# Linear attention's key and value biases moved into PSUM by an identity matmul, with a shorter chain around it, in a two-layer transformer kernel on eight cores

## The chip, the cores and the metric

The kernel runs as one program on the 8 NeuronCores of one Trainium2 chip, in two dies of four (cores 0 to 3 and 4 to 7). The metric is the device time of the slowest core, in microseconds (us); lower is better. Each core computes its own 256 output tokens and exchanges nothing with the others.

## What is computed

Two transformer layers on x of shape (2, 1024, 256). Each layer is `x = x + ga * attention(h)` and then `x = x + gb * experts(h)`, with `h = layernorm(x) * (1 + c) + s`, where shifts, scales and gates come from a small conditioning product. Layer 0 has softmax attention with 16 heads and 32 experts of width 96, of which each token weighs 8. Layer 1 has linear attention and 8 experts of width 128 (2 per token) with a shared expert of width 512:

```python
Q = elu(x @ wq.T + bq) + 1          # per head of 16
K = elu(x @ wk.T + bk) + 1
V = x @ wv.T + bv
KV = einsum('bhsd,bhse->bhde', K, V)
out = einsum('bhsd,bhde->bhse', Q, KV) / (einsum('bhsd,bhd->bhs', Q, K.sum(-2)) + 1e-8)
attention = out @ wo.T + bo
# experts of layer 1
combine = renormalised top 2 of softmax(x @ w_gate)
y = sum over e of combine[e] * (silu(x @ g_e) * (x @ u_e)) @ d_e  +  (silu(x @ g_s) * (x @ u_s)) @ d_s
```

## The kernel before

A core holds the 1024 tokens of its batch element, rolled so that its own 256 come first: 8 tiles of 128 tokens (`NT`), in 2 chunks of 4 tiles (`CT`); its own are 2 tiles (`NO`). Keys and values are needed of all 8 tiles, queries and output of 2. Matrix products that need precision are done as three fp16 products (high by high, low by high, high by low halves), so a norm's output exists as `hT` (f32), `hhi` and `hlo`. The order of work is written out by hand for each engine, and the engines meet in semaphores (`wait_ge`, `then_inc`); each engine works through its own list strictly in order.

*First expert layer* (`experts(0, ...)`): for each of two chunks 24 steps, one for 128 columns of expert width (`NF0 = 24`). Per step TensorE does gate and up products (12 matmuls) and, two steps late, the down products (12 of 256 columns); ScalarE a silu (line 677) and a cast (line 670), VectorE three products (lines 1506, 1418, 1524). In the second chunk the weights of the routing come by broadcast DMAs on SP (line 392), three steps ahead (`AHEAD`). Between the steps of the second chunk the next layer's attention starts for the four tiles of the first chunk (`next_layer`): norm, transposes, keys and values (`keys_values`), queries, and their features.

*Second chunk's tiles* come after the last step, since they need the second chunk's expert output. Their part of the program is the stretch that the change touches. They are two pieces, (2, 1) and (2, 2), of two tiles each:
- VectorE (`add_experts`, lines 1421 to 1442) multiplies the down products by the gate (`gated`, line 1427), adds them to x (`added`, line 1433), takes statistics (lines 1190, 1193), normalises (`xhat`, line 1217), applies scale and shift to transposed tiles (line 1326), makes low halves (line 1336), adds the bias to keys and values out of PSUM (`keys_values`, lines 1395, 1397), and makes the key features `min(exp(k), 1) + max(k, 0)` (lines 1403, 1404).
- ScalarE takes square roots (line 537), makes high halves (line 529) and exp of the keys (line 654). A change of function set puts an ACT_TABLE_LOAD in front.
- TensorE (lines 1133 to 1171) transposes (line 742), multiplies keys and values (line 985, 6 matmuls of 512 columns a tile), sums key-value products over all tiles (`keys_values_sum`, line 1003, f32, two a tile; the trace has two records for each f32 matmul), and the numerators (line 1153), output transposes (line 1159) and output projection (line 1165). `keep_clock` (line 818) is work without use that fills waits: 16, 4, 4 and later 12 matmuls.
- SP loads `wo1` and `bo1` (line 396) when all down products are done, since they overlay the first layer's weights; POOL then multiplies them by the gate and adds the bias to x (lines 495 to 500).

*Second expert layer* (`experts(1, ...)`): 12 steps for 256 tokens, the four of the shared expert first. Router logits are a TensorE product (line 898), subtracted from their maximum on VectorE (line 1347); ScalarE's exp (`router_exp`, line 593) stands behind the silu of step 1; VectorE makes the weights (lines 1359 to 1389), TensorE transposes them (line 937).

```python
            for k in range(2):
                keys_values_sum(0, k)
            pe.wait_ge(hlo_ready, halves_before(2, 1) + KT)
            keys_values(CT, 4)
            norm_tr(2, 2)
            keys_values(CT + 1, 5)
            keep_clock(W1[:, 0, 0, :], 2, 4)
```

## Time and profile before

| | |
|---|---|
| median of 3 runs | 545.01 us (543.16 to 545.12) |
| profiled execution, its own time | 544.51 us |
| span of its slowest core (core 4) | 542.5 us |
| spans of the 8 cores | 538.4 to 542.5 us |
| TensorE (PE) busy on core 4 | 508.6 us, 94% |
| VectorE (DVE) | 364.2 us, 67% |
| ScalarE (ACT) | 262.5 us, 48% |
| GpSimd (POOL) | 170.6 us, 31% |

The span is from the first to the last instruction of one core; the execution's time adds about 2 us around the slowest span. Busy shares are averages over stages that differ: the first two thirds are softmax attention and the first expert layer, and the stretch at hand is some 34 us near the end. "Granted clock" is TensorE's clock as a share of 2.4 GHz; it has two levels, 1.00 and 0.50. In a timeline a row that merges several instructions has their count behind an x, and in brackets the idle time of the engine before it and what ended the wait.

### The profile page before, as it was taken

To read this page: it belongs to the slowest core of one execution; us is meant where nothing else is said; L and a number is where in the kernel's file an instruction comes from. 1 tells how busy PE (TensorE), PEld (TensorE's weight loads), DVE (VectorE), ACT (ScalarE), POOL (GpSimd) and SP (SyncE) were. 2 spreads that over 40 slices of the span, in tenths; PEclk is the share of its full clock that TensorE was granted. 3 is DMA by queue.
4 is the path that set the end of the run, shared out by engine and by line. 5 is a ranking of instruction groups with operands and counts; after the bars stand their busy time and mean duration, and the time that the engine had idled before them with its cause. 6 is when DMAs were issued, how large, how long until landed. Compare 5 with 4: busy or idle time off the path is not lost.

```text
span 542.5 us, 7901 instructions; the slowest of 8 cores (538.4 to 542.5 us)
## 1 busy us (share of the span) xinstructions
PE 508.6 (94%) x2945; PEld 238.0 (44%) x2945; DVE 364.2 (67%) x614; ACT 262.5 (48%) x484; POOL 170.6 (31%) x295
## 2 busy tenths in 40 slices
PE   8889999999999999988999999999999999987896
PEld 4323222222222222531455666656565565645574
DVE  4678898888889997355555368676664555584554
ACT  3523677776777767387422142532442163322531
POOL 4502950000000355849992039993000000020000
PEclk9989999999999999999999999999999999988899
DMA  5753645300000030313331003224322122000000
GB/s 158 210 145 90 145 99 156 78 0 2 0 2 3 5 118 1 117 60 116 120 118 62 1 0 117 70 106 103 79 62 62 52 60 68 10 30 0 2 1 19
DMA packets 15733, 35.89 MB, mean 66 GB/s; under 512 B 3966, under 2 KB 5726, under 8 KB 15468
## 3 DMA queue, kind: packets, MB, share of 16 engines
q1 hardware_dynamic: 11376, 17.49, 12.8%
q0 software_dynamic: 3584, 17.29, 9.8%
q10 hardware_dynamic: 736, 0.62, 0.5%
q8 instruction: 23, 0.38, 0.3%
q14 instruction: 14, 0.11, 0.1%
HBM read 28.62 MB, written 0.33 MB: 53 GB/s over the span
## 4 chain that ended last, share of the span: by engine, by line
PE 73%; DVE 14%; ACT 6%; DMA 3%; issue 2%; ACTq 1%; SPq 0%; DVEq 0%
PE psum L1033 24%; PE psum L1106 11%; PE psum L879 10%; PE psum L865 10%; DVE mpart L1255 6%; PE psum L793 5%; PE psum L889 3%; ACT shared L631 2%; DMA x<-in_x 2%; PE psum L985 1%; PE psum L748 1%; PE psum L1056 1%; DVE arena L1247 1%; ACT arena L578 1%; DVE st L1190 1%
## 5 line engine op out<-in xcount | busy, mean ns | idle before, releaser
L1255 DVE TENSOR_REDUCE mpart<-psum 128x2 f16<-128x1024 f32 x128 | 150.2, 1218 | 19.9 <-PE psum L793 18.9
L631 ACT ACTIVATE shared<-psum 128x512 f32<-128x512 f32 x256 | 132.8, 604 | 48.9 <-PE psum L865 48.8
L1033 PE MATMUL psum<-arena 128*128 128x512 f16 (+1 forms) x720 | 154.4, 361 | 1.2 <-DVE shared L1506 0.7
L677 ACT ACTIVATE shared<-psum 128x512 f32<-128x512 f32 (+1 forms) x60 | 33.2, 554 | 141.5 <-PE psum L1033 141.3
L1506 DVE TENSOR_TENSOR shared<-psum,shared 128x512 f32<-128x512 f32 (+1 forms) x56 | 36.6, 653 | 95.0 <-PE psum L1033 91.5
L1033 PEld LDWEIGHTS psum<-arena 128*128 128x128 f16 x720 | 70.6, 99 | 61.7 <-issue 1.7
L865 PE MATMUL psum<-arena 97*128 97x512 f16 x256 | 82.3, 386 | 9.7 <-ACT shared L631 8.9
L470 POOL CAST arena<-stage 128x256 f16<-128x256 f32 x114 | 41.9, 414 | 149.9 <-PE psum L879 118.2
L1106 PE MATMUL psum<-arena,shared 128*128 128x256 f16 x648 | 80.6, 273 | 1.1 <-DVE shared L1418 0.9
L474 POOL TENSOR_TENSOR arena<-stage,arena 128x256 f16<-128x256 f32 x114 | 78.0, 714 | 1.6
L1106 PEld LDWEIGHTS psum<-arena,shared 128*128 128x128 f16 x648 | 62.3, 98 | 20.2 <-DVE shared L1418 2.1
L879 PE MATMUL psum<-shared,arena 128*32 128x512 f32 x512 | 68.2, 604 | 0.1
L865 PEld LDWEIGHTS psum<-arena 97*128 97x128 f16 x256 | 19.8, 97 | 77.6 <-ACT shared L631 56.7
L793 PE MATMUL psum<-arena 32*128 32x512 f16 x256 | 49.7, 389 | 2.5 <-DVE mpart L1255 1.2
L1418 DVE TENSOR_TENSOR shared<-arena,shared 128x512 f16<-128x512 f32 (+1 forms) x60 | 42.4, 707 | 1.9 <-ACT shared L670 1.9
L670 ACT ACTIVATE shared<-arena 128x512 f16<-128x512 f32 (+1 forms) x60 | 34.8, 579 | 5.5 <-DVE arena L1524 5.5
L793 PEld LDWEIGHTS psum<-arena 32*128 32x128 f16 x256 | 11.9, 91 | 57.8 <-DVE mpart L1255 31.0
L495 POOL TENSOR_TENSOR arena<-arena,gate 128x256 f32<-128x256 f32 x2 | 1.9, 945 | 105.4 <-DMA arena<-in_bo 105.4
L818 PE MATMUL psum<-arena 128*128 128x512 f16 (+1 forms) x79 | 21.5, 417 | 1.4 <-DVE arena L1184 1.4
L1524 DVE TENSOR_TENSOR arena<-psum,shared 128x512 f32<-128x512 f32 (+1 forms) x32 | 19.7, 615 | 0.5 <-PE psum L1056 0.5
L1524 DVE TENSOR_TENSOR arena<-onehot,shared 128x512 f32<-128x512 f32 x24 | 16.4, 684 | 1.3 <-DMA onehot<-routing_d 1.3
L879 PEld LDWEIGHTS psum<-shared,arena 128*32 128x32 f32 x512 | 10.1, 108 | 15.5 <-ACT shared L631 11.8
(172 smaller groups left out, 405.9 us busy)
## 6 DMA issues: line engine op xcount, KB each, us to landing
stage<-in_w_moe POOLq DMA_DIRECT2D x19, 768.0 KB, 5.2
arena<-arena SPq DMA_DIRECT2D x48, 128.0 KB, 2.7
onehot<-routing_d SPq DMA_DIRECT2D x16, 192.0 KB, 3.1
onehot<-routing_d SPq DMA_DIRECT2D x16, 128.0 KB, 3.0
arena<-in_wmod SPq DMA_DIRECT2D x1, 1536.0 KB, 13.2
arena<-in_wmod SPq DMA_DIRECT2D x1, 1024.0 KB, 7.5
onehot<-routing_d SPq DMA_DIRECT2D x16, 64.0 KB, 2.9
onehot<-in_onehot POOLq DMA_DIRECT2D x1, 768.0 KB, 7.9
```

Source lines behind the costliest of these rows:

```text
L470: ins = v.tensor_copy(w_h[:, k, o], src[:, k, o])
L474: ins = v.tensor_tensor(w_l[:, k, o], src[:, k, o], w_h[:, k, o], ALU.subtract)
L631: nc.scalar.activation(probs[:, r % 2, i, :], bank[score_slot(h, r, i) % 3], ACT.Exp, scale=DH ** -0.5).then_inc(exp_done, 1)
L793: ins = mm(ps[:, o * CH:(o + 1) * CH], srcq[rows, g, 0, q * CH + t * P:q * CH + (t + 1) * P], srck[rows, g, 0, kh * CH:(kh + 1) * CH], sta ...
L865: mm(bank[slot % 3], kst[0:97, g, i, r * P:(r + 1) * P], qst[0:97, g, i, q * CH:(q + 1) * CH], start=True, stop=True).then_inc(s_ready, 1)
L879: ins = mm(bank[3][32 * i:32 * i + 32, :], vals[:, r, c:c + 32], probs[:, r % 2, i, :], start=(r == 0), stop=(r == NT - 1))
L1033: ins = mm(bank[b][:, 0:w], W[:, j, wh, o:o + P], h[:, k, cols], start=(n == 0), stop=(n == len(terms) - 1))
L1106: ins = mm(bank[t // 2][:, (t % 2) * D:(t % 2 + 1) * D], act_h[:, tau % 4, t * P:(t + 1) * P], W[:, jw, wh, 2 * D:3 * D], start=(j == 0 an ...
L1255: v.tensor_reduce(mpart[:, h % 2, kh, t * HG + 2 * j:t * HG + 2 * j + 2], ps.rearrange("p (o s) -> p o s", o=2), AX.X, ALU.max).then_inc(m ...
L1418: v.tensor_tensor(alo[:, tau % 4, 0:w], wgu[:, tau % 2, 0:w], ahi[:, tau % 4, 0:w], ALU.subtract).then_inc(s["a_ready"], 1)
L1506: v.tensor_tensor(gu[:, e, 0:w], bank[4][:, 0:w], sil[:, e, 0:w], ALU.mult).then_inc(s["u_read"], 1)
L1524: v.tensor_tensor(wgu[:, e, 0:w], weight, gu[:, e, 0:w], ALU.mult).then_inc(s["wgu_done"], 1)
```

## The change

- **Biases by matmul.** Before the products of the last four tiles, TensorE writes the biases into four PSUM banks (4, 5, 2, 3) as identity times `bkv`, in f32, and the products add to that. These 4 matmuls stand where 16 of `keep_clock` stood. VectorE's bias additions for these tiles go.
- **Keys and values out of PSUM.** ScalarE takes exp straight from PSUM and copies the values to SBUF; VectorE combines from PSUM. The pieces are tiles 0 and 1, then 2, then 3. A dummy exp loads the table ahead of the last high halves.
- **Sums by tile.** `keys_values_sum` runs over the same pieces; of 4 and 4 `keep_clock` matmuls 3 are left, after the first piece. Numerators go by half (hh) first, each half waiting for its own block of the sum, into banks 6 and 7.
- **VectorE's end of the chunk.** The second sum moves behind the normalisations of piece (2, 1); the memset of ones goes to step 9 of the second chunk. Piece (2, 2) is transposed into other columns of banks 6 and 7. ScalarE's square root of (2, 2) stands between the two high halves of (2, 1).
- **Output weights.** `wo1` and `bo1` are loaded on SP ahead of step 12's broadcast of the second chunk, after a wait for the down products of step 5; POOL's work on them follows.
- **Last norm.** Statistics of each of the two tiles right after its residual.
- **Router.** Exp stands in front of `experts(1, ...)`, ahead of silu 0.

```diff
+                if j == WO_AT:
+                    sp.wait_ge(moe[0]["down_done"], NF0 + W0_BELOW)
+                    for dst, s_ in ((wo1[:, :, :], a["wo1"]), (bo1, a["bo1"])):
+                        sp.dma_start(dst, s_).then_inc(ld_l1, 16)
...
-            sp.wait_ge(moe[0]["down_done"], NC * NF0)
-            for dst, s_ in ((wo1[:, :, :], a["wo1"]), (bo1, a["bo1"])):
-                sp.dma_start(dst, s_).then_inc(ld_l1, 16)
...
-                    if l == 1 and tau == 1:
-                        router_exp(2, E1, NO)
...
             norm_sd(2, 1)
+            high_halves(2, 1, (0,))
             norm_sd(2, 2)
-            high_halves(2, 1)
+            high_halves(2, 1, (1,))
+
+            nc.scalar.activation(red[:, 0, 0:1], eps[:, :], ACT.Exp)
             high_halves(2, 2)
-            for k in range(2):
-                key_exp(1, k)
+            for t, n in ((0, 2), (2, 1), (3, 1)):
+                act.wait_ge(kvps_ready, CT + t + n)
+                nc.scalar.activation(tmpb[:, t * D:(t + n) * D].rearrange("p (t d) -> p t d", t=n),
+                                     kv_psum(t, n)[:, :, 0:D], ACT.Exp).then_inc(ek_ready, 1)
+                nc.scalar.activation(kv1[:, t:t + n, D:KVW].rearrange("p t (h e) -> p t h e", h=2)[:, :, :, 0:P],
+                                     kv_psum(t, n)[:, :, D:2 * D].rearrange("p t (h e) -> p t h e", h=2),
+                                     ACT.Copy).then_inc(v1_ready, 1)
...
             high_halves(3, 0)
+            router_exp(2, E1, NO)
             experts(1, NF1, 1, OWN)
...
+            def biases(b):
+                mm(bank[b], ident[:, :], bkv[:, :], start=True, stop=False)
...
-            keep_clock(W1[:, 0, 0, :], 6, 16)
+            pe.wait_ge(ld_bkv, 16)
+            pe.wait_ge(moe[0]["a_ready"], NC * NF0)
+            for t in range(CT):
+                biases(KV_BANK[t])
+            pe.wait_ge(q_ready, KT)
...
+            for done, (n0, n1) in enumerate(((CT, CT + 2), (CT + 2, CT + 3), (CT + 3, CT + 4))):
+                pe.wait_ge(k_ready, 2 + done + 1)
+                keys_values_sum(n0, n1)
+                if done == 0:
+                    keep_clock(W1[:, 0, 0, :], 6, 3)
+            for hh in range(2):
+                pe.wait_ge(kvb_ready, hh + 1)
+                for n in range(NO):
+                    ins = mm(bank[6 + n][:, hh * D:hh * D + 136], qT[:, hh, n * P:(n + 1) * P], kvb[:, hh, :],
...
+                        gated(1)
+                        xhat(2, 1)
+                        dve.wait_ge(s["y_read"], c * ct // 2 + 2)
+                        added(1)
+                        dve.wait_ge(x_new, 2 * NT)
+                        stats(2, 2)
...
+            for done, (t, n) in enumerate(((0, 2), (2, 1), (3, 1))):
+                place = tmpb[:, t * D:(t + n) * D].rearrange("p (t d) -> p t d", t=n)
+                dve.wait_ge(ek_ready, 2 + done + 1)
+                step(v.tensor_scalar(place, place, 1.0, None, ALU.min))
+                dve.wait_ge(v1_ready, done + 1)
+                v.scalar_tensor_tensor(kv1[:, t:t + n, 0:D], kv_psum(t, n)[:, :, 0:D], 0.0, place, ALU.max,
+                                       ALU.add).then_inc(k_ready, 1)
...
+                dve.wait_ge(x_new, 2 * NT + n + 1)
+                last = v.bn_stats(st6[:, n, :], x[:, n, :])
```

The first place is VectorE at the end of the second chunk (L1427 gated product, L1433 sum, L1217 normalisation). Before:

```order
L1427 TENSOR_TENSOR arena<-psum,gate 128x512
L1433 TENSOR_TENSOR x<-arena,x 128x512 [waits y_read0]
L1551 MEMSET arena 128x4x2
L1215 RECIPROCAL rs<-sd 128x2 [waits ln_sd,dve_self]
L1217 TENSOR_SCALAR arena<-x,mv,rs 128x256 [waits dve_self]
L1217 TENSOR_SCALAR arena<-x,mv,rs 128x256
L1190 BN_STATS st<-x 128x6 [waits x_new]
```

and with the change (L1459, L1465 and L1249 are the same three):

```order
L1459 TENSOR_TENSOR arena<-psum,gate 128x512
L1247 RECIPROCAL rs<-sd 128x2 [waits ln_sd]
L1249 TENSOR_SCALAR arena<-x,mv,rs 128x256 [waits dve_self]
L1249 TENSOR_SCALAR arena<-x,mv,rs 128x256
L1465 TENSOR_TENSOR x<-arena,x 128x512 [waits y_read0]
L1222 BN_STATS st<-x 128x6 [waits x_new]
```

The second sum has moved from ahead of the normalisations to behind them, and the memset is gone from there.

The second place is TensorE from the products of tiles 2 and 3 (L985) over the sums (L1003) and `keep_clock` (L818) to the numerators (L1153). Before:

```order
L818 MATMUL psum<-arena 128x512 x4
L985 MATMUL psum<-arena 128x512 [waits hlo_ready]
L985 MATMUL psum<-arena 128x512 x11
L1003 MATMUL psum<-arena 128x129 [waits k_ready]
L1003 MATMUL psum<-arena 128x129 x3
L818 MATMUL psum<-arena 128x512 x4
L1003 MATMUL psum<-arena 128x129 [waits k_ready]
L1003 MATMUL psum<-arena 128x129 x3
L1153 MATMUL psum<-arena,wsel 128x136 [waits q_ready,kvb_ready]
L1153 MATMUL psum<-arena,wsel 128x136 x3
```

and with the change (L1012, L1029, L841 and L1184 in turn):

```order
L1012 MATMUL psum<-arena 128x512 [waits hlo_ready]
L1012 MATMUL psum<-arena 128x512 x11
L1029 MATMUL psum<-arena 128x129 [waits k_ready]
L1029 MATMUL psum<-arena 128x129 x3
L841 MATMUL psum<-arena 128x512 x3
L1029 MATMUL psum<-arena 128x129 [waits k_ready]
L1029 MATMUL psum<-arena 128x129
L1029 MATMUL psum<-arena 128x129 [waits k_ready]
L1029 MATMUL psum<-arena 128x129
L1184 MATMUL psum<-arena,wsel 128x136 [waits kvb_ready]
L1184 MATMUL psum<-arena,wsel 128x136
L1184 MATMUL psum<-arena,wsel 128x136 [waits kvb_ready]
```

The four fill-in matmuls ahead of tiles 2 and 3 are gone, the second piece of the sums is two with a wait each, and the first numerators wait for one `kvb_ready` only.

The third place is ScalarE from the last high halves (L529) into the second expert layer (L677 silu, L670 cast, L593 the router's exp). Before:

```order
L529 ACTIVATE arena<-psum,mod 128x256 [waits h32_ready,tr_done]
L677 ACT_TABLE_LOAD
L677 ACTIVATE shared<-psum 128x256 [waits g_ready1] x2
L670 ACTIVATE shared<-arena 128x256 [waits wgu_done1]
L593 ACT_TABLE_LOAD
L593 ACTIVATE prob<-prob 128x2x8 [waits lgs_ready]
L677 ACT_TABLE_LOAD [waits wgu_done1]
L677 ACTIVATE shared<-psum 128x256 [waits g_ready1]
L670 ACTIVATE shared<-arena 128x256 [waits wgu_done1]
```

and with the change (L545, L693, L686 and L609 in turn):

```order
L545 ACTIVATE arena<-psum,mod 128x256 [waits h32_ready,tr_done]
L609 ACT_TABLE_LOAD
L609 ACTIVATE prob<-prob 128x2x8 [waits lgs_ready]
L693 ACT_TABLE_LOAD
L693 ACTIVATE shared<-psum 128x256 [waits g_ready1] x2
L686 ACTIVATE shared<-arena 128x256 [waits wgu_done1]
L693 ACTIVATE shared<-psum 128x256 [waits wgu_done1,g_ready1]
L686 ACTIVATE shared<-arena 128x256 [waits wgu_done1]
```

The exp has moved ahead of both first silus, and one of the two silu table loads is gone.

## Rows read from the trace of the kernel before

**Rows 1.** Span and mean granted clock of two cores.

```profile
core 1: 542.1 us, clock 0.987
...
core 4: 542.5 us, clock 0.987
```

**Rows 2.** The page's chain that ended last, by engine.

```profile
PE 73%; DVE 14%; ACT 6%; DMA 3%; issue 2%; ACTq 1%; SPq 0%; DVEq 0%
```

**Rows 3.** Core 4's engines in one step: busy us (count), granted clock, DMA share, GB/s.

```profile
core 4: us, PE busy (x) PEld busy (x) DVE busy (x) ACT busy (x) POOL busy (x), PEclk, DMA share, GB/s
457.11:461.01 3.90, 3.90 (x27) 2.33 (x25) 1.89 (x3) 1.11 (x2) 0.00 (x0) 1.00 0.24 73
```

**Rows 4.** Timeline of TensorE, core 0: start, us, engine, line, names, count, idle before.

```profile
473.53 3.62 PE L818 MATMUL psum<-arena 128*128 128x512 f16 x16
479.67 0.66 PE L742 MATMUL psum<-ident,arena 128*128 128x128 f32 x4 [2.52 <-DVE arena L1217]
...
482.84 1.47 PE L985 MATMUL psum<-arena 128*128 128x512 f16 x6 [0.73 <-DVE arena L1336]
...
486.93 2.76 PE L985 MATMUL psum<-arena 128*128 128x512 f16 x12
...
492.64 1.16 PE L1003 MATMUL psum<-arena 128*128 128x129 f32 x8 [1.16 <-DVE arena L1404]
...
497.52 1.89 PE L1165 MATMUL psum<-arena,wsel 128*128 128x256 f32 x8
...
504.13 1.03 PE L898 MATMUL psum<-gw,arena 128*128 128x8 f32 x8 [1.18 <-DVE arena L1326]
505.02 5.76 PE L1033 MATMUL psum<-arena 128*128 128x256 f16 x36
...
514.40 0.28 PE L937 MATMUL psum<-idb,prob 128*24 128x128 bf16 x2 [1.03 <-DVE prob L1384]
```

**Rows 5.** Timeline of TensorE, core 4.

```profile
479.57 0.66 PE L742 MATMUL psum<-ident,arena 128*128 128x128 f32 x4 [2.49 <-DVE arena L1217]
...
498.37 3.41 PE L1165 MATMUL psum<-arena,wsel 128*128 128x256 f32 x8
...
506.50 1.03 PE L898 MATMUL psum<-gw,arena 128*128 128x8 f32 x8 [1.18 <-DVE arena L1326]
```

**Rows 6.** TensorE of core 4 in two stretches: busy us (count), granted clock, DMA.

```profile
481.00:484.25 3.25, 3.25 (x14) 0.50 0.00 0
498.00:501.25 3.25, 3.25 (x9) 0.50 0.00 0
```

**Rows 7.** Timeline of VectorE, core 0.

```profile
474.60 0.69 DVE L1433 TENSOR_TENSOR x<-arena,x 128x512 f32<-128x512 f32 x1
...
477.04 1.11 DVE L1433 TENSOR_TENSOR x<-arena,x 128x512 f32<-128x512 f32 x1
...
478.41 1.20 DVE L1217 TENSOR_SCALAR arena<-x,mv,rs 128x256 f32<-128x256 f32 x2
...
482.89 0.73 DVE L1217 TENSOR_SCALAR arena<-x,mv,rs 128x256 f32<-128x256 f32 x2
...
485.09 0.99 DVE L1326 TENSOR_SCALAR arena<-psum,mod 128x256 f32<-128x256 f32 x2
486.11 0.76 DVE L1336 TENSOR_TENSOR arena<-arena 128x256 f16<-128x256 f32 x2
...
493.71 0.29 DVE L1571 TENSOR_TENSOR arena<-psum,bd 128x128 f32<-128x128 f32 x1 [1.13 <-PE psum L1003]
```

**Rows 8.** Timeline of POOL, core 0.

```profile
476.88 1.85 POOL L495 TENSOR_TENSOR arena<-arena,gate 128x256 f32<-128x256 f32 x2 [105.40 <-DMA arena<-in_bo]
```

**Rows 9.** Timeline of ScalarE, core 0.

```profile
505.87 0.38 ACT L677 ACTIVATE shared<-psum 128x256 f32<-128x256 f32 x1 [0.38 <-PE psum L1033]
...
508.76 1.28 ACT L593 ACT_TABLE_LOAD   x1
510.06 0.21 ACT L593 ACTIVATE prob<-prob 128x16 f32<-128x16 f32 x1
```

More of the change, by code:

```diff
@@ L57 @@
 AHEAD = 3
-BKV_AT = 7
+BKV_AT, WO_AT, ONES_AT = 7, 12, 9
 BESIDE = (2, 4, 5, 6, 8, 9, 10, 12, 13, 14)
@@ L125, in build @@
         assert O_L1 + 17408 + 2 * 136 * 4 <= O_W1
+        W0_BELOW = -(-(O_L1 + 7168) // (2 * WT * 2))
+        KV1_BELOW = -(-O_L1 // (2 * WT * 2))
+        assert W0_BELOW <= WO_AT - AHEAD and KV1_BELOW <= ONES_AT - 2
         x = sb("x", [P, NT, D])
@@ L251, in build @@
             sem("q_ready"))
+        v1_ready = sem("v1_ready")
         kvb_ps, kvb_ready, num_ready, o_ready, otr_done, oT_ready, xb_ready = (
@@ L279, in tr_bank, with tr_out @@
             if n == 2:
-                return (6, 2, 6)[c] + k
+                return 6 + k
             return 2 * c + k
+        def tr_out(n, c, k):
+            at = NO * P if (n, c) == (2, 2) else 0
+            return bank[tr_bank(n, c, k)][:, at:at + tiles(n, c) * P]
         def score_slot(h, r, i):
@@ L741, in norm_tr @@
                         m = first_tile(n, c) + t
-                        ins = nc.tensor.transpose(bank[tr_bank(n, c, k)][:, t * P:(t + 1) * P],
+                        ins = nc.tensor.transpose(tr_out(n, c, k)[:, t * P:(t + 1) * P],
                                                   xh[:, m // CT, m % CT, k * P:(k + 1) * P], ident[:, :])
@@ L985, in keys_values @@
                     ins = mm(bank[b], h[:, k, n * P:(n + 1) * P], W1[:, NF1 + k, wh, 0:2 * D],
-                             start=(o == 0), stop=(o == len(terms1) - 1))
+                             start=(n < CT and o == 0), stop=(o == len(terms1) - 1))
                 ins.then_inc(kvps_ready, 1)
@@ L995, in queries, with keys_values_sum @@
                 ins.then_inc(qps_ready, 1)
-            def keys_values_sum(c, k):
-                pe.wait_ge(k_ready, 2 * c + k + 1)
-                for n in range(c * CT + 2 * k, c * CT + 2 * k + 2):
+            def keys_values_sum(n0, n1):
+                for n in range(n0, n1):
                     for hh in range(2):
@@ L1464, in next_layer @@
                         step(v.memset(kv0[:, :, D + P:KVW:P + 1], 1.0))
+                    if j == ONES_AT:
+                        dve.wait_ge(s["down_done"], nf + KV1_BELOW)
+                        step(v.memset(kv1[:, :, D + P:KVW:P + 1], 1.0))
                     if KV2 <= j < KV2 + CT:
@@ L1549, in _ @@
             experts(0, NF0, NC, CH)
-            step(v.memset(kv1[:, :, D + P:KVW:P + 1], 1.0))
-            xhat(2, 1)
-            dve.wait_ge(x_new, 2 * NT)
-            stats(2, 2)
             modulated(2, 1)
@@ L1588, in _ @@
                 v.tensor_tensor(x[:, n, :], bank[6 + n % 2][:, 0:D], x[:, n, :], ALU.add).then_inc(x_new, 1)
-            dve.wait_ge(x_new, 2 * NT + NO)
-            stats(3, 0)
+                dve.wait_ge(x_new, 2 * NT + n + 1)
+                last = v.bn_stats(st6[:, n, :], x[:, n, :])
+            step(last)
+            for n in range(NO):
+                last = v.bn_aggr(mv[:, n, :], st6[:, n, :])
+            last.then_inc(ln_var, 1)
             xhat(3, 0)
```

72 lines of the change are left out of this document (29 added, 43 removed).

## The prediction

> **What bounds the kernel now.** I read the span and clock of each core first: the slowest core, 4, takes 542.5 us, and core 1 takes 542.1 [rows 1]. Then the chain that ended last: TensorE holds 73% of it, VectorE 14%, ScalarE 6% [rows 2], so the kernel is bound by TensorE except where TensorE depends on a chain through the other two. A step in the second chunk of the first expert layer takes 3.90 us and holds 3.90 of TensorE, 1.89 of VectorE and 1.11 of ScalarE [rows 3]; small work put on VectorE, POOL or a DMA queue there is hidden. The stretch that changes comes after it: the second layer's attention, from the last down projection to the logits of its router. There the engines wait for each other, so I read the timelines. On core 0 the first transposes start at 479.67 and the logits at 504.13: 24.46 us [rows 4]. Core 4 goes from 479.57 to 506.50: 26.93 [rows 5]. The 2.47 between them is the clock: core 4 shows a granted clock of 0.50 (1.2 of 2.4 GHz) at 481 and again at 498 [rows 6], and its output projection takes 3.41 us where core 0's takes 1.89 [rows 4, 5]. So I make the sum on core 0, and treat the clock apart.
>
> **Up to the first transposes.** VectorE runs gated product 0, its sum (0.69), statistics, gated product 1, its sum (477.04, 1.11 us), a memset, a reciprocal and the two normalisations (478.41, 1.20 us) [rows 7]. Two edits act. The second sum moves behind the normalisations and the memset into the chunk's 10th step. And POOL's four operations on the output weights and bias, which ran from 476.88 [rows 8] over both slow VectorE rows, move into the chunk with their loads: without them the same forms take 0.69 and 0.73 [rows 7]. So the reciprocal starts where the second sum did, 477.0, the normalisations run 477.16 to 477.89, and the transposes start at 477.94: 1.73 earlier. TensorE does not hold this up: its 16 fp16 fill-in matmuls (3.62 us) become 4 f32 ones of 512 columns, and 4 f32 ones of 256 columns take 1.89 less a tail that overlaps, 1.7 [rows 4], so 3.4 us, until 476.95. Were VectorE still hindered, 0.9 of the 1.73 would be lost.
>
> The Trainium skill (TensorE: Matmul & The Clock Gate, Part 4: PE-mode transpose) says that transposes don't count as busy for the clock gate, and (HAM oscillation) that gaps in TensorE's work bring the clock down. That speaks against dropping fill-in matmuls between transposes; as a rival it is (a).
>
> **Up to the first new key and value matmuls.** Behind the normalisations VectorE has the moved sum (0.69), statistics of the two last tiles (about 1.0), two modulations (0.99) and two low halves (0.76) [rows 7]: the low halves are ready at 481.3. ScalarE's square root of the last tiles now stands between its two high halves of the pair before; it is short and its statistics are done by then. The matmuls begin at 481.35, before at 482.84 [rows 4]. Saved so far 1.49: of the 1.73, 0.24 goes back.
>
> **Up to tiles 2 and 3.** 4.09 us before (482.84 to 486.93 [rows 4]). Without the two bias additions that stood ahead of them, VectorE's modulations start when the transposes allow it, and the low halves are ready at 484.95, with TensorE idle some 0.5 where it had fill-ins. So 3.63; saved 1.95.
>
> **Up to the end of the key-value sums.** Before, 486.93 to 493.71, where VectorE first reads them: 6.78, with TensorE idle 1.16 ahead of the last sums [rows 4, 7]. The chain was additions, exp, minimum and combination over two tiles. Now the bias is in PSUM, exp reads PSUM, and the pieces are 2, 1 and 1 tiles. Of the last tile, whose matmuls end at 487.6: exp and copy on ScalarE, each like the 256 column activation of 0.38 [rows 9]; minimum, at most half of 0.73; combination, at most the 0.69 of 512 columns [rows 7]: ready at 488.8 to 489.2. TensorE meanwhile has four of the sums (8 records, 1.16 [rows 4], 0.94 without the tail), 3 fill-ins (16 took 3.62, so 0.65) and one more tile (0.5), and starts the last at 489.65. So TensorE sets the end: 484.98 to 490.26, 5.28 us, saved 3.45 so far. The exp's table load (1.28 [rows 9]) comes by the dummy exp at 480.5, where ScalarE waits anyway; were it late, it would cost up to that.
>
> **Up to the logits.** The numerator matmuls in another order let VectorE start 0.1 earlier. One of two statistics is hidden behind the second residual: about 0.3, since one is like one normalisation, half of 0.73. Saved 3.85.
>
> **The router's exp.** Before, ScalarE loaded exp's table at 508.76 and silu's again after it, between silus 1 and 2, and the router's weights kept TensorE waiting 1.03 [rows 4, 9]. Now exp comes before silu 0: the logits are read about 505.6, exp 0.21 and the load 1.28 [rows 9] put silu 0 at 507.1 instead of 505.87, and its product at 508.0. The first 18 of the 36 matmuls (5.76 us [rows 4]) keep TensorE until 507.9, so it waits about 0.1, at the full clock about 0.9. The weights then come after VectorE's own work, about 513.7 instead of 514.4; at the full clock the gain is about 0.4. I take 0.65. Bounds: loses 0.6 if the late silu is passed on, gains 1.03 if the wait goes.
>
> The Trainium skill (ScalarE: Activation LUTs, What ACT_TABLE_LOAD costs) adds about 1.4 us of drain to each load. Here the exp starts 0.02 after the end of its load [rows 9], which speaks against it; by the page silu 0 would come at least 1.4 later again and this edit would lose a microsecond.
>
> **Edits at nothing.** The two loads in the chunk stand on SP ahead of a broadcast that is asked for three steps of 3.90 [rows 3] early; the wait that they add is for a down projection already done. POOL is idle there. If this cover failed, one step would slip by under 1 us.
>
> **Sum.** 1.73 - 0.24 + 0.46 + 1.50 + 0.1 + 0.3 + 0.65 = 4.5 us, the same on every core. Core 1 goes from 542.1 to 537.6, core 4 to 538.0 with its low stretches and 535.6 without. The slowest is then at 537.6 to 538.0 instead of 542.5. Of the profiled execution's own 544.51 that leaves about 539.8. It lies 0.5 below the median of the runs (545.01), so I put **540.2 us** against that. A measurement can tell about 0.5% (2.7 us) from no change: the bound of faster and same.
>
> **The rivals.** (a) *The clock falls instead* (slower). Fill-ins of 16, 4 and 4 matmuls become 0, 0 and 3. Of its work between 477.9 and 490.1 TensorE has some 10.6 us at the full level (by [rows 4]: 24 matmuls of 512 columns 5.2, 32 records of sums 3.8, transposes and fill-ins 1.6). Each microsecond of it at 0.50 costs one more; beyond 4.5 us the kernel is slower, and with nearly all of it low it takes 549. For it: core 4 fell after 2.49 us of nothing [rows 5, 6]. Against: that gap shrinks to 1.0, the bias matmuls fill the time before it, and core 0 came through its longer gaps with the output projection at full speed [rows 4]. Chance 0.04. (b) *The clock stays up more*: the gaps of 2.5 and 1.16 go, so that the cores that pay 2.47 no longer do, and the slowest of eight falls further: 1.5 more, 538.7. Chance 0.22. (c) *The gain comes in part*: ScalarE, which now holds exp and copy of each piece in its queue, is late for the combination, and the late silu 0 is passed on. With 0.65 turned into -0.6 and half of the 1.50 lost: 542.2. Chance 0.12. (d) *VectorE stays slow* in the sum and the normalisations although POOL is gone (0.9 less), besides (c) in part: 542.8, no change by the bound. Chance 0.07. The forecast has 0.55.
>
> **How the numbers follow.** The forecast's own range is 539.2 to 541.2. With most of (b) below and (c) above, the range is 538.3 to 542.4; (a), (d) and the outer parts of (b) and (c) are left out, under 2 in 10. Faster: forecast, (b) and three quarters of (c), 0.86; same: the rest of (c) and (d), 0.10; slower: (a), 0.04.
>
> **What would show it.** At the full level, first transposes to logits 24.46 - (3.85 - 1.73) = 22.3 us; VectorE's second sum at 0.69 and normalisations at 0.73 with POOL idle; no idle TensorE ahead of the last two pieces of the sums; one load between the router's exp and silu 0 and none after it; less than 1.03 of waiting for the router's weights. Wrong would be a wait for ek_ready or v1_ready ahead of the last sums, or 0.50 between 478 and 490.

## The result and the profile after

| | before | with the change |
|---|---|---|
| median of four executions | 545.01 us (543.16 to 545.12) | 540.06 us (539.37 to 568.77) |
| ratio of times | 1 | 0.9909, 95% interval 0.9887 to 0.9931 |
| slowest span in the profiled execution | 542.5 us | 537.9 us |
| time of the profiled execution | 544.51 us | 539.94 us |

Faster by 0.9%, or 4.95 us, which is clear of no change. Executions in which one die ran longer at a lower clock, such as one of the four with the change (568.77 us, which the median counts) and all three of no_dummy below, are left out of every ratio and comparison of whole times here. The spans and clocks of the cores, as in [rows 1]:

```profile
core 2: 537.9 us, clock 0.985
...
core 5: 533.0 us, clock 0.995
```

The slowest core is 2, the fastest 5. Core 5 ran the changed stretch at the full clock level, so its timeline answers to [rows 4]. TensorE's (L1132 last down projection, L1008 biases, L765 transposes, L1012 keys and values, L1029 sums, L841 fill-ins, L1197 output projection, L921 logits, L1059 expert products, L960 router transposes):

```profile
470.62 1.48 PE L1132 MATMUL psum<-arena,shared 128*128 128x256 f16 x12 [0.51 <-DVE shared L1450]
471.94 3.60 PE L1008 MATMUL psum<-stage,ident 128*128 128x512 f32 x8
476.34 0.63 PE L765 MATMUL psum<-ident,arena 128*128 128x128 f32 x4 [0.80 <-DVE arena L1249]
...
479.59 1.47 PE L1012 MATMUL psum<-arena 128*128 128x512 f16 x6 [0.84 <-DVE arena L1368]
...
483.38 2.76 PE L1012 MATMUL psum<-arena 128*128 128x512 f16 x12 [0.59 <-DVE arena L1368]
485.99 1.05 PE L1029 MATMUL psum<-arena 128*128 128x129 f32 x8
486.88 0.81 PE L841 MATMUL psum<-arena 128*128 128x512 f16 x3
487.52 1.06 PE L1029 MATMUL psum<-arena 128*128 128x129 f32 x8
...
492.19 1.89 PE L1197 MATMUL psum<-arena,wsel 128*128 128x256 f32 x8
...
498.48 1.03 PE L921 MATMUL psum<-gw,arena 128*128 128x8 f32 x8 [1.18 <-DVE arena L1358]
...
502.39 2.25 PE L1059 MATMUL psum<-arena 128*128 128x256 f16 x18 [0.90 <-DVE arena L1548]
...
507.52 0.28 PE L960 MATMUL psum<-idb,prob 128*24 128x128 bf16 x2 [0.92 <-DVE prob L1416]
```

From the last down projection (470.62) to the first transposes it is 5.72 us, before 7.46 (472.21 to 479.67); from there to the logits 22.14, before 24.46 [rows 4]. All bias matmuls fit into the time in which VectorE prepares: TensorE still idles 0.80 behind them (each of the 4 is noted as two records). Ahead of L1029 at 485.99 and 487.52 no idle is noted: TensorE and not the chain sets the end of the sums. It waits 0.90 for VectorE's first product in the second expert layer (502.39) and 0.92 for the router's weights (507.52).

VectorE on core 5, the rows that answer to [rows 7] (L1249 normalisations, L1465 second sum, L1358 modulations, L1601 combination, L1608 first reading of the sums):

```profile
475.45 0.74 DVE L1249 TENSOR_SCALAR arena<-x,mv,rs 128x256 f32<-128x256 f32 x2
476.11 0.68 DVE L1465 TENSOR_TENSOR x<-arena,x 128x512 f32<-128x512 f32 x1
...
477.78 0.96 DVE L1358 TENSOR_SCALAR arena<-psum,mod 128x256 f32<-128x256 f32 x2
...
486.95 0.42 DVE L1601 SCALAR_TENSOR_TENSOR arena<-psum,arena 128x256 f32<-128x256 f32 x1
488.49 0.29 DVE L1608 TENSOR_TENSOR arena<-psum,bd 128x128 f32<-128x128 f32 x1 [1.12 <-PE psum L1029]
```

The normalisations are at 0.74 (1.20 before) and the moved sum at 0.68 (1.11). The last combination starts at 486.95 and is ready at 487.37, 0.15 ahead of TensorE's row of sums at 487.52; the row holds the sums of tiles 2 and 3, and only its second half needs this combination.

ScalarE on core 5, as [rows 9]:

```profile
478.97 1.28 ACT L729 ACT_TABLE_LOAD   x1
...
498.56 1.28 ACT L609 ACT_TABLE_LOAD   x1
499.96 0.21 ACT L609 ACTIVATE prob<-prob 128x16 f32<-128x16 f32 x1
500.19 1.28 ACT L693 ACT_TABLE_LOAD   x1
501.49 0.66 ACT L693 ACTIVATE shared<-psum 128x256 f32<-128x256 f32 x2
```

The dummy exp's table load (478.97) ends at 480.25, when ScalarE has nothing to do until the transposes of the last tiles. Behind the last norm there is one load for the router's exp and one for the silus, both ahead of silu 0 at 501.49; the row holds silus 0 and 1, one right behind the other.

Core 2 had the lower clock level in two places, in the output projection, as core 4 before [rows 5, 6], and behind the logits. Its output projection and its first expert products:

```profile
494.85 3.39 PE L1197 MATMUL psum<-arena,wsel 128*128 128x256 f32 x8
...
503.53 5.90 PE L1059 MATMUL psum<-arena 128*128 128x256 f16 x36
```

and the granted clock (third column from the end) over parts of both:

```profile
494.40:497.60 3.20, 3.20 (x9) 0.51 0.00 0
504.70:507.80 3.10, 3.00 (x15) 0.50 0.00 0
```

### The profile page after: what moved, and what is told of

Read it like the earlier page. It is cut to its first block, busy times and chain, and to the rows that moved or that the text cites. A ratio compares the mean times of both kernels' runs of the same rounds, so it can differ in the third digit from the quotient of the medians.

```text
span 537.9 us, 7872 instructions; the slowest of 8 cores (533.0 to 537.9 us)
## 1 busy us (share of the span) xinstructions
PE 506.9 (94%) x2932; PEld 237.0 (44%) x2932; DVE 361.9 (67%) x608; ACT 262.9 (49%) x488; POOL 169.9 (32%) x295
## 3 DMA queue, kind: packets, MB, share of 16 engines
q0 software_dynamic: 3584, 17.29, 10.4%
## 4 chain that ended last, share of the span: by engine, by line
PE 76%; DVE 15%; ACT 5%; issue 2%; DMA 2%; ACTq 1%; DVEq 0%
PE psum L1059 25%; PE psum L1132 12%; PE psum L902 10%; PE psum L888 10%; DVE mpart L1287 6%; PE psum L816 5%; PE psum L912 3%; ACT shared L647 2%; PE psum L1012 2%; PE psum L771 1%; PE psum L1082 1%; DMA x<-in_x 1%; DVE st L1222 1%; DVE arena L1279 1%; PE psum L841 1%
## 5 line engine op out<-in xcount | busy, mean ns | idle before, releaser
L1059 PE MATMUL psum<-arena 128*128 128x512 f16 (+1 forms) x720 | 154.2, 361 | 0.8 <-DVE shared L1546 0.7
L693 ACT ACTIVATE shared<-psum 128x512 f32<-128x512 f32 (+1 forms) x60 | 33.2, 554 | 142.1 <-PE psum L1059 141.9
L1059 PEld LDWEIGHTS psum<-arena 128*128 128x128 f16 x720 | 70.5, 99 | 61.1 <-issue 1.7
L1132 PE MATMUL psum<-arena,shared 128*128 128x256 f16 x648 | 80.6, 273 | 1.1 <-DVE shared L1450 0.9
L1132 PEld LDWEIGHTS psum<-arena,shared 128*128 128x128 f16 x648 | 62.3, 98 | 20.2 <-DVE shared L1450 2.1
L888 PEld LDWEIGHTS psum<-arena 97*128 97x128 f16 x256 | 19.8, 97 | 77.6 <-ACT shared L647 56.7
L686 ACT ACTIVATE shared<-arena 128x512 f16<-128x512 f32 (+1 forms) x60 | 34.8, 579 | 5.6 <-DVE arena L1564 5.6
L841 PE MATMUL psum<-arena 128*128 128x512 f16 (+1 forms) x58 | 16.6, 429 | 1.4 <-DVE arena L1216 1.4
L902 PEld LDWEIGHTS psum<-shared,arena 128*32 128x32 f32 x512 | 10.1, 108 | 15.5 <-ACT shared L647 11.8
L912 PE MATMUL psum<-wsel,arena 128*128 128x256 f32 x64 | 15.3, 382 | 0.6 <-DVE arena L1342 0.6
```

Of the source, the lines that this page charges most:

```text
L888: mm(bank[slot % 3], kst[0:97, g, i, r * P:(r + 1) * P], qst[0:97, g, i, q * CH:(q + 1) * CH], start=True, stop=True).then_inc(s_ready, 1)
L902: ins = mm(bank[3][32 * i:32 * i + 32, :], vals[:, r, c:c + 32], probs[:, r % 2, i, :], start=(r == 0), stop=(r == NT - 1))
L1059: ins = mm(bank[b][:, 0:w], W[:, j, wh, o:o + P], h[:, k, cols], start=(n == 0), stop=(n == len(terms) - 1))
L1132: ins = mm(bank[t // 2][:, (t % 2) * D:(t % 2 + 1) * D], act_h[:, tau % 4, t * P:(t + 1) * P], W[:, jw, wh, 2 * D:3 * D], start=(j == 0 an ...
```

## The experiments

The timeline is compared by four parts. At the full clock B, C and D repeat on all cores of a kernel to 0.01 or 0.02 us, and so does A where POOL does not work beside it; that is far finer than whole times are: **A**, the start of the last down projection to the first transposes on TensorE; **B**, from there to VectorE's first reading of the sums; **C**, from there to the logits; **D**, from the logits to the router's transposes. A range is given where cores differ. "Low" counts the cores of the profile, of eight, with 0.50 in the output projection, which adds 1.6 to 2.3 us to C. The last column is the ratio to the time of the kernel before on the same chip; "-" is where there is none.

| kernel | A | B | C | D | low | ratio |
|---|---|---|---|---|---|---|
| before | 7.03 to 7.46 | 14.04 | 10.42 | 9.39 | 3 | 1 |
| the change | 5.72 | 12.15 | 9.99 | 9.04 | 2 | 0.9909 |
| late_weights | 6.13 to 6.49 | 12.69 | 9.98 | 9.04 | 0 | 0.9911 (0.9881 to 0.9941) |
| exp_late | 5.72 | 12.16 | 9.99 | 9.39 | 3 | 0.9936 (0.9908 to 0.9964) |
| all_but_bias | 5.62 | 14.22 | 10.10 | 9.04 | 4 | - |
| no_fill | 5.71 | 11.72 | 9.99 | 9.04 | 1 | 0.9900 (0.9870 to 0.9930) |
| early_weights_only | 6.57 | 14.05 | 10.41 | 9.39 | 2 | 1.0006 (0.9979 to 1.0034) |
| reorder_only | 6.10 to 6.34 | 14.75 | 10.42 | 9.39 | 1 | - |
| no_dummy | 5.71 | 12.26 | 9.98 | 9.04 | 2 | - |
| no_bias | 5.71 | 12.78 to 13.94 | 9.99 | 9.04 | 0 | - |
| pair_sums | 5.71 | 12.86 | 9.99 | 9.04 | 1 | - |
| hidden_fill | 5.71 | 11.71 | 9.98 | 9.04 | 0 | 0.9848 (0.9812 to 0.9884) |
| after_again | 5.72 | 12.16 | 9.98 | 9.04 | 0 | 0.9911 (0.9889 to 0.9933) |
| hidden_again | 5.71 | 11.72 | 9.98 | 9.04 | 0 | 0.9886 (0.9852 to 0.9921) |

The theory was that of the prediction: the gain is the sum of shortened chains, the same on every core, with the clock on top. The rivals were that the clock makes most of it, that VectorE's slow rows have nothing to do with POOL, and that ScalarE's longer queue or the late silu 0 eats a part. Code is cut at "...".

**late_weights: output weights loaded late again.**

```diff
-                if j == WO_AT:
-                    sp.wait_ge(moe[0]["down_done"], NF0 + W0_BELOW)
-                    for dst, s_ in ((wo1[:, :, :], a["wo1"]), (bo1, a["bo1"])):
...
+            sp.wait_ge(moe[0]["down_done"], NC * NF0)
+            for dst, s_ in ((wo1[:, :, :], a["wo1"]), (bo1, a["bo1"])):
```

> The changed kernel with the loads of wo1 and bo1 put back behind the last down projection. Theory (POOL hinders VectorE where they overlap): the normalisations take about 1.2 instead of 0.74 and the second sum about 1.1 instead of 0.69; last down projection to first transposes 6.2 instead of 5.72, transposes to logits 22.5 instead of 22.14 on cores at the full clock; 540.9 us. Rival (the two slow VectorE rows were slow for another reason): 5.7 and 22.1, 540.1 us.

VectorE's normalisations and moved sum on core 0, and POOL's first row beside them:

```profile
477.92 1.36 DVE L1247 TENSOR_SCALAR arena<-x,mv,rs 128x256 f32<-128x256 f32 x2
479.20 1.21 DVE L1463 TENSOR_TENSOR x<-arena,x 128x512 f32<-128x512 f32 x1
```

```profile
477.68 1.46 POOL L509 TENSOR_TENSOR arena<-arena,gate 128x256 f32<-128x256 f32 x2 [105.85 <-DMA arena<-in_bo]
```

1.36 and 1.21 instead of 0.74 and 0.68, once POOL works beside them: A grew by 0.4 to 0.8, B by 0.54, more than expected. The loads themselves moved too, so they could be the cause as well. VectorE's busy time in two stretches of this core (then the granted clock, the DMA share and GB/s) speaks against that:

```profile
475.50:477.50 2.00, 1.93 (x6) 1.00 0.56 197
477.50:480.45 2.95, 2.88 (x6) 1.00 0.00 0
```

While the DMA engines were 56% busy, VectorE's first sum took its usual 0.69; the slow rows lie where nothing was transferred and POOL worked. That POOL's work is what hinders VectorE is shown here, and from the other side by the next experiment. The whole time, 0.9911, can't be told from the 0.9909 of the change, and the 540.9 us expected lies in its interval too; no core of its profile had the lower level in the output projection.

**early_weights_only: the loads moved on the kernel before, nothing else.**

```diff
+                if j == WO_AT:
+                    sp.wait_ge(moe[0]["down_done"], NF0 + W0_BELOW)
+                    for dst, s_ in ((wo1[:, :, :], a["wo1"]), (bo1, a["bo1"])):
+                        sp.dma_start(dst, s_).then_inc(ld_l1, 16)
...
-            sp.wait_ge(moe[0]["down_done"], NC * NF0)
-            for dst, s_ in ((wo1[:, :, :], a["wo1"]), (bo1, a["bo1"])):
-                sp.dma_start(dst, s_).then_inc(ld_l1, 16)
```

> The kernel before with the loads of wo1 and bo1 moved into the chunk and nothing else. Theory (POOL hinders VectorE): second sum 0.69 instead of 1.11, normalisations 0.74 instead of 1.20, so last down projection to first transposes 6.5 instead of 7.4, and transposes to logits 24.4; 544.1 us. Rival: 7.4 and no change in time.

Core 1, second sum and normalisations:

```profile
479.79 0.69 DVE L1436 TENSOR_TENSOR x<-arena,x 128x512 f32<-128x512 f32 x1
...
480.74 0.74 DVE L1220 TENSOR_SCALAR arena<-x,mv,rs 128x256 f32<-128x256 f32 x2
```

0.69 and 0.74, and A 6.57 on every core: 0.8 to 0.9 less than on seven of the eight cores before (7.35 to 7.46), 0.5 less than on the eighth (7.03), core 6, where the second sum was through before POOL began and took 0.69. The whole time did not move (1.0006, with an interval that holds the expected 0.9983). The profile shows a new place of the lower level: on four cores the clock now fell behind the router's transposes, here on core 1, where six down matmuls take 1.46 instead of 0.83:

```profile
515.71 1.46 PE L1109 MATMUL psum<-arena,shared 128*128 128x256 f16 x6
```

On those four the last part of the program, from the router's transposes on, took 27.0 to 27.1 us instead of 25.5. Fewer falls ahead of it made up for that: from the last down projection to the end the average core took 67.8 us instead of 68.7, so the gain is there. It was lost ahead of the stretch, where the average core began 1.5 us later than before (473.6 to 472.2). The early loads are not shown to cause that: with them too, the average start lies at 472.2 to 473.1 in the other profiles but that of no_dummy.

**reorder_only: VectorE's new order alone, on the kernel before.**

```diff
+                        gated(1)
+                        xhat(2, 1)
+                        dve.wait_ge(s["y_read"], c * ct // 2 + 2)
+                        added(1)
+                        dve.wait_ge(x_new, 2 * NT)
+                        stats(2, 2)
...
-            step(v.memset(kv1[:, :, D + P:KVW:P + 1], 1.0))
-            xhat(2, 1)
-            dve.wait_ge(x_new, 2 * NT)
-            stats(2, 2)
```

> The kernel before with only VectorE's new order at the end of the chunk (second sum behind the normalisations, memset in the chunk, the square root between the high halves), POOL's work where it was. Theory: last down projection to first transposes 6.1 to 6.5 instead of 7.4, transposes to the next matmuls 3.8 instead of 3.17, transposes to logits 25.1 instead of 24.46 at the full clock, so 0.3 to 0.7 less in all. Rival (the sum only changes places): no less in all.

Normalisations and second sum on core 1:

```profile
476.01 1.38 DVE L1219 TENSOR_SCALAR arena<-x,mv,rs 128x256 f32<-128x256 f32 x2
477.31 1.21 DVE L1435 TENSOR_TENSOR x<-arena,x 128x512 f32<-128x512 f32 x1
```

A fell by some 1.1, and B grew by 0.71: both rows, now next to each other, run beside POOL. A plus B was 21.5 before on four of the five cores that were at the full clock there; it is some 21.0 here (0.5 less), 20.6 with early weights alone (0.9 less), and 19.8 with both (all_but_bias, 1.7 less). The two together give more than the sum of the two alone, likely because the normalisations then start earlier and unhindered at once; that reason was not tested.

**all_but_bias: everything but the biases in PSUM with what reads them there, the small pieces and the fewer fill-ins.** On the kernel before: the early loads as above, VectorE's order as above, the router's exp and the statistics as in the change.

```diff
+            router_exp(2, E1, NO)
...
-            dve.wait_ge(x_new, 2 * NT + NO)
-            stats(3, 0)
+                dve.wait_ge(x_new, 2 * NT + n + 1)
+                last = v.bn_stats(st6[:, n, :], x[:, n, :])
```

> The kernel before with all of the change except the biases by matmul, exp and copy out of PSUM, the sums by tile and the fill-ins: early output weights, VectorE's new order, statistics by tile, exp ahead of the silus. Theory (the chain behind the key and value products gives 2.0 of the gain): down to transposes 5.7, transposes to logits 24.2 instead of 22.14 at the full clock, logits to router 9.04; 542.2 us. Rival (most of the gain is the clock that no longer falls): transposes to logits 22.5 at the full clock, with low stretches on most cores.

B 14.22 instead of 12.15: this part of the change gives 2.07, C 0.1. Four of eight cores had the lower level in the output projection, three of them also through the numerators before it. Two executions took 543.3 and 543.4 us, 1.1 more than expected.

**pair_sums and no_fill: what of this is the piece size, what the fill-ins.**

```diff
-            for t, n in ((0, 2), (2, 1), (3, 1)):
+            for t, n in ((0, 2), (2, 2)):
...
-                if done == 0:
-                    keep_clock(W1[:, 0, 0, :], 6, 3)
```

> The changed kernel without the 3 fill-ins and with the last two tiles as one piece. Theory (smaller pieces shorten the chain, 11.72 without fill-ins): transposes to last sums 12.6 to 12.8, TensorE waiting about 1.0 ahead of the last sums. Rival (the piece size does not matter, only the biases): 11.7 to 11.9.

The last sums in TensorE's timeline, core 0:

```profile
488.88 1.16 PE L1029 MATMUL psum<-arena 128*128 128x129 f32 x8 [1.08 <-DVE arena L1599]
```

TensorE waits 1.08 for the combination of two tiles, and B is 12.86. With the pieces of the change and only the fill-ins gone:

```diff
                 keys_values_sum(n0, n1)
-                if done == 0:
-                    keep_clock(W1[:, 0, 0, :], 6, 3)
```

> The changed kernel without the 3 fill-in matmuls between the sums. Theory (TensorE and not the chain sets the end of the sums): the last sums start 0.3 to 0.6 earlier, until the combination of the last tile holds them; transposes to logits 21.6 to 21.8; 539.6 us if the clock stays. Rival (the clock needs them): 0.50 in the output projection on more than 2 of 8 cores, 1.7 us more there, 541 us.

All eight sums in one row, core 1:

```profile
488.82 2.15 PE L1029 MATMUL psum<-arena 128*128 128x129 f32 x16
```

B is 11.72. Both kernels are without the 3 fill-ins, so they compare piece sizes alone. The biases in PSUM, with exp and copy from there and the fill-ins that went, give 14.22 - 12.86 = 1.36, pieces of one tile 12.86 - 11.72 = 1.14, and the 3 fill-ins, which in the change lie in no wait, take 0.43 back: 2.07 together. In this profile one core of eight fell in the output projection, two with the change: no sign that the clock needs them. The whole time, 0.9900, can't be told from the change's 0.9909.

**no_dummy: the table load at the first exp.**

```diff
-            nc.scalar.activation(red[:, 0, 0:1], eps[:, :], ACT.Exp)
```

> The changed kernel without the dummy exp, so that the table is loaded in front of the first exp of keys. Theory: that exp starts 1.3 later, its combination is ready at about the end of the matmuls of tiles 2 and 3, so TensorE waits 0 to 0.3 for it: transposes to last sums 12.15 to 12.4. Rival (the load is on the path): 13.4.

ScalarE on core 1, at the first piece:

```profile
482.30 1.28 ACT L732 ACT_TABLE_LOAD   x1
483.59 0.60 ACT L732 ACTIVATE arena<-psum 128x512 f32<-128x512 f32 x1
```

The load of 1.28 now stands right ahead of the first piece's exp, but only 0.11 of it reaches B: TensorE multiplies tiles 2 and 3 meanwhile.

**no_bias: is the bias matmuls' time needed by the clock?** The kernel leaves the bias of the last four tiles out of its result; only its times count.

```diff
-            for t in range(CT):
-                biases(KV_BANK[t])
...
-                             start=(n < CT and o == 0), stop=(o == len(terms1) - 1))
+                             start=(o == 0), stop=(o == len(terms1) - 1))
```

> The changed kernel without the four bias matmuls; the keys and values of the last four tiles leave the bias out. Theory: last down projection to first transposes stays 5.72, as TensorE idles there anyway, but it now idles 4.3 us, so the granted clock is 0.50 behind the transposes on most cores, which costs 0.7 to 1.7 up to the last sums. Rival (the bias matmuls do nothing for the clock): 12.15 up to the last sums on all cores.

Core 2, transposes and first sums:

```profile
480.27 1.08 PE L765 MATMUL psum<-ident,arena 128*128 128x128 f32 x4 [4.23 <-DVE arena L1247]
481.15 3.65 PE L1029 MATMUL psum<-stage 128*128 128x129 f32 x16
```

and the granted clock there:

```profile
480.30:484.50 4.20, 4.20 (x20) 0.50 0.01 4
```

A is unchanged, but TensorE idled 4.23 us ahead of the transposes, where the change has 0.80, and all eight cores had 0.50 behind them, for longer on some than on others; B grew by 0.63 to 1.79. With the change no core had 0.50 there. So the matmuls that carry the bias also hold the clock, and they cost no time.

**exp_late: the router's exp back behind silu 1.**

```diff
                     if tau >= 1:
                         cast(tau - 1)
+                    if l == 1 and tau == 1:
+                        router_exp(2, E1, NO)
...
-            router_exp(2, E1, NO)
```

> The changed kernel with the router's exp back behind the silu of step 1. Theory: logits to router transposes 9.4 instead of 9.04 at the full clock and 10.3 instead of 9.67 at the lower one, all else unchanged; 540.5 us. Rival (the late first silu eats the gain): 9.0 and 9.7, or less, 540.1 us or less.

D is 9.39 instead of 9.04 at the full level, 10.1 to 10.4 instead of 9.67 at the lower one, as expected. The late first silu does not eat the gain. What was not expected is on cores 1 and 7, where D ran at the full level and the clock fell behind it. Core 1:

```profile
510.13 0.34 PE L961 MATMUL psum<-idb,prob 128*24 128x128 bf16 x2 [1.03 <-DVE prob L1417]
510.40 1.46 PE L1133 MATMUL psum<-arena,shared 128*128 128x256 f16 x6
511.65 2.44 PE L1060 MATMUL psum<-arena 128*128 128x256 f16 x12
```

Six down matmuls take 1.46 instead of 0.83 and 12 expert products 2.44 instead of 1.47. On these cores the rest of the program took 27.2 and 27.3 us instead of 25.5. Over all profiles here, that happened on 9 of 32 cores with the exp behind silu 1 (4 in early_weights_only, 3 in reorder_only, 2 here, none in the kernel before), and on none of 80 with the exp ahead of the silus, where 26.0 was the most. So the router's edit gives more than its 0.35 on some cores, which neither the prediction nor the expectation reckoned with; by what it keeps the clock there is open. The whole time, 0.9936, lies above the 0.9909 of the change, but the intervals overlap.

**hidden_fill and hidden_again: fill-ins only where TensorE waits.**

```diff
-                if done == 0:
-                    keep_clock(W1[:, 0, 0, :], 6, 3)
...
             for n in range(NO):
+                keep_clock(W1[:, 0, 0, :], 2, (3, 1)[n])
                 pe.wait_ge(o_ready, n + 1)
```

> The changed kernel without the 3 fill-ins between the sums, and with 3 and 1 fill-ins ahead of the two pairs of output transposes, where TensorE idles 0.85 and 0.45. Theory: they lie in the wait and cost nothing, and the output projection runs at the full clock on all 8 cores: transposes to logits 21.7 everywhere; 539.4 us. Rival (they end late and delay the transposes, or the clock falls all the same): 21.9 or more, or 23.4 on some cores.

after_again is the change and hidden_again is hidden_fill, both as they were, once more side by side:

> The changed kernel once more, beside the next one. Theory: 5.72, 22.14 and 9.04 in the three parts at the full clock, 0.50 in the output projection on 1 to 3 of 8 cores and behind the logits on 3 to 5; 540.0 us.

> The changed kernel with the 3 fill-ins taken from between the sums and 3 and 1 put into the waits ahead of the output transposes, once more. Theory: 21.70 on every core, no 0.50 in the output projection; 1.0 to 1.8 us less than the changed kernel. Rival (that no core fell was chance): one core or more falls there, and the time is 0.4 less.

Numerators, fill-ins and transposes of the first tile, and the fill-in behind them, on core 1 of hidden_again:

```profile
492.94 1.19 PE L1182 MATMUL psum<-arena,wsel 128*128 128x136 f32 x8 [0.40 <-DVE arena L1608]
493.98 0.81 PE L841 MATMUL psum<-arena 128*128 128x512 f16 x3
494.99 0.44 PE L1190 MATMUL psum<-ident,arena 128*128 128x128 f32 x2 [0.20 <-DVE arena L1618]
495.26 0.38 PE L841 MATMUL psum<-arena 128*128 128x512 f16 x1
```

The transposes keep their place (2.05 behind the numerators' start, 2.04 with the change; C is the same), and B is 11.71 or 11.72 on all 16 profiled cores. None fell in the output projection, where of the 32 cores of four profiles with the change's code in that stretch (the change, late_weights, exp_late and after_again) 5 did, and 9 of 64 with no_fill, pair_sums, no_dummy and no_bias, which have it too. At that rate 16 cores without one would come by chance about 1 time in 11, so that the fill-ins hold the clock there is likely, not shown. Against the kernel before it measured 0.9848 and 0.9886, the change 0.9909 and 0.9911. Side by side the medians were 539.15 and 540.42 us, 1.3 apart, of which 0.43 is the shorter B. Averaged over the 8 cores the spans were 534.8 and 535.9 us (6 and 5 executions), 1.1 less with a 95% interval of 0.4 to 1.7: the gain is clear of nothing, that it is more than the 0.43 is likely, not shown. It is the fastest version of this study by its ratios.

## Why the prediction was right

| part, full clock | before | forecast saving | measured saving |
|---|---|---|---|
| last down projection to first transposes | 7.46 | 1.73 | 1.74 |
| to the first new products | 3.17 | -0.24 | -0.08 |
| to tiles 2 and 3 | 4.09 | 0.46 | 0.30 |
| to VectorE's first reading of the sums | 6.78 | 1.50 | 1.67 |
| to the output projection | 3.81 | 0.1 | 0.11 |
| to the logits | 6.61 | 0.3 | 0.32 |
| to the router's transposes | 9.39 | 0.4 | 0.35 |
| the same at the lower level | 10.27 | 0.65 | 0.60 |
| sum | | 4.5 | 4.4 to 4.7 |

The full level before is read on core 2, the only one that had it behind the logits too:

```profile
504.34 1.03 PE L898 MATMUL psum<-gw,arena 128*128 128x8 f32 x8 [1.19 <-DVE arena L1326]
...
513.73 0.28 PE L937 MATMUL psum<-idb,prob 128*24 128x128 bf16 x2 [1.03 <-DVE prob L1384]
```

**The time** came out at 540.06, forecast 540.2, and the slowest span fell by 4.6, forecast 4.5 to 4.9. The direction and the mechanism held: each chain's saving is in its own row. That the slowest span fits so well is in part luck. The slowest core before, 4, began its last down projection at 472.15 and needed 70.35 us from there; the slowest after, 2, began at 473.10 and needed 64.80. That is 5.55 less: 4.4 from the chains and 1.1 from a clock that fell in fewer places, where the prediction had left core 4's low stretches as they were; a later start took 0.95 back. Such starts lie between 470.2 and 474.2 in both profiles, at 472.2 and 472.4 on average, so the loads and the memset in the chunk cost nothing that shows. Averaged over the cores the spans fell from 540.9 to 535.5, by 5.4, again about 1 us more than the chains give.

**Up to the first transposes** both reasons held and were shown apart: POOL's work beside VectorE costs 0.8 to 0.9 on most cores of the kernel before (early_weights_only), for which the prediction named 0.9, and the order then gives 0.95 more (6.57 to 5.62, all_but_bias). The change itself is at 5.72; what takes the 0.1 is open. The 1.74 for 1.73 hides two small misses: the normalisations began 4.83 behind the down projection, reckoned 4.95, and the transposes 0.89 behind them, reckoned 0.78. POOL's operations, called four, are five by its rows (two, one and two).

**The three middle terms** were off by 0.16, 0.16 and 0.17. What was given back behind the transposes was 0.08, not 0.24: VectorE's work from the moved sum to the low halves took 3.4, as reckoned, but the sum began 0.66 behind the normalisations' start instead of 0.73, while the transposes came 0.11 later than reckoned. The next stretch saved 0.30 instead of 0.46, so that the products of tiles 2 and 3 began within 0.01 of the place reckoned, 7.04 behind the transposes: the two misses cancel. The saving at the sums was sized too small by 0.17: from the fill-ins' end on, the sums of tiles 2 and 3 and VectorE's reading took 0.97 (487.52 to 488.49) where 0.5 and 0.61 were reckoned.

**TensorE sets the end of the sums**: no idle stands ahead of the last two pieces, and no_fill made the stretch 0.43 shorter. VectorE's last combination and first reading there, core 1:

```profile
489.78 0.42 DVE L1599 SCALAR_TENSOR_TENSOR arena<-psum,arena 128x256 f32<-128x256 f32 x1
490.89 0.29 DVE L1606 TENSOR_TENSOR arena<-psum,bd 128x128 f32<-128x128 f32 x1 [0.68 <-PE psum L1029]
```

The reading comes 0.69 behind the combination's end (490.20), with the change 1.12 (487.37 to 488.49). The 0.43 between them is all that the fill-ins cost, not the 0.65 of three, because without them the combination sets the end: at the pace of the change, 0.89 for the first four sums and 0.97 for the rest, the reading would come at 490.68, and it comes at 490.89.

**The table load**, which late "would cost up to that", 1.28, costs 0.11 where it is late (no_dummy): the bound holds, but most of the load is covered.

**The router's exp** gave 0.35 and 0.60 for 0.4 and 0.65. The first product was late by 0.90 at the full level, forecast 0.9. The drain of about 1.4 us per load that the Trainium skill (ScalarE: Activation LUTs, What ACT_TABLE_LOAD costs) adds did not show: between the exp's end (500.17) and silu 0 (501.49) there are 1.32 us, and the load alone is 1.28 of them.

**The clock.** Rival (a), that it falls instead, did not come about, but it is real: without the bias matmuls all eight cores fall (no_bias). The Trainium skill (TensorE: Matmul & The Clock Gate, HAM oscillation) warns that gaps in TensorE's work bring the clock down, and the trace of no_bias agrees, with 4.23 us of nothing; in the change, where 0.80 is left, it did not happen. Of the three cores that fell at the first transposes before, none was left with the change or in after_again. The step that the prediction left out is the third place, behind the logits: 7 of 8 cores had 0.50 there before, 3 with the change and none in after_again. That it would stay as it was had been taken for granted in setting the router's term at 0.65, the saving at the lower level; a core that no longer falls there saves more, 1.23 against core 0's 10.27 before. With the first transposes it is the part of (b) that came, at about 1 us where 1.5 was named, and the later start of core 2 hid it in the slowest span. How much of it belongs to the edits and how much to where the clock happens to fall is open: the count behind the logits goes from 0 to 7 of 8 among the profiles with the exp ahead of the silus. Rivals (c) and (d) did not show: no wait for ScalarE ahead of the last sums, and VectorE's rows at full speed.

## What to carry to other kernels

Look for work that an otherwise waiting engine can take over with use: here fill-in matmuls became the bias addition, at the same length, and took VectorE's bias additions off the chain. Move small work of a neighbour engine away from a serial chain even if it is itself off the path: POOL's rows made VectorE's 0.4 to 0.6 us longer each. In a program with a dropping clock, judge a change by parts of the timeline on cores at the same level; whole times mix in where the clock happens to fall, and where the stretch happens to begin, as early_weights_only showed with 0.8 to 0.9 us saved on most cores and none seen.

## What the runs showed of the hardware

VectorE and POOL slow each other, and no row of the profile names it as a wait. Over the cores of the kernel before, late_weights and reorder_only VectorE's f32 sum took 0.99 to 1.22 beside POOL and 0.68 or 0.69 without, its two normalisations 1.14 to 1.51 and 0.74. POOL's first two products took 1.85 in [rows 8] and 1.41 in the chunk with the change. Not every row is slowed. On core 0 before, VectorE's two statistics at 479.53, beside POOL's additions to x (479.54 to 480.95), took 0.74, and 0.75 without POOL at 475.32.

With the change POOL's work on the output weights and bias runs in the chunk; its last row, the bias added to x:

```profile
411.85 1.74 POOL L516 TENSOR_TENSOR x<-x,gate 128x256 f32<-128x256 f32 x2
```

and the VectorE product beside it and beside the POOL row before it (410.61 to 411.78) takes 1.21 us, where the next one takes 0.68:

```profile
411.12 1.21 DVE L1564 TENSOR_TENSOR arena<-onehot,shared 128x512 f32<-128x512 f32 x1
...
416.24 0.68 DVE L1564 TENSOR_TENSOR arena<-onehot,shared 128x512 f32<-128x512 f32 x1
```

It is hidden there, as TensorE's step is longer.

Where the clock falls varies between kernels with the same code from the logits on: before, 7 of 8 cores fell behind the logits; in early_weights_only and reorder_only 4 cores did, and 4 and 3 fell later instead, behind the router's transposes, at a price of 1.5 to 1.6 us instead of 0.7 to 1.3. With one profile of each, whether the moved waits ahead did that or chance was not settled.
